# A graph network with 3 of 16 edge blocks fetched by TensorE in place of 4

## The chip, the core and the metric

The kernel runs on one core of one Trainium2 chip. The metric is the device time of the program in microseconds (us). The kernel before took 7107.48 us, the median of three runs (7106.24 to 7463.31).

## The reference, cut to what matters

The input is a graph of 6250 nodes with 64 channels and 200000 edges, sorted by destination. Three GATv2 attention layers with 4 heads are followed by one GIN-like layer with edge attributes, batch statistics over the nodes and two small matrix products.

```python
h = jnp.maximum(_layernorm(x, axis=-1), 0.0)
# three times:
xl = (x @ Wl).reshape(N, H, O)
xr = (x @ Wr).reshape(N, H, O)
s = leaky_relu(xl[src] + xr[dst], 0.2)
e = einsum('eho,ho->eh', s, a)
m = segment_max(e, dst); ex = exp(e - m[dst]); denom = segment_sum(ex, dst)
out = segment_sum(xl[src] * (ex / (denom[dst] + 1e-16))[:, :, None], dst)
# then, once:
msg = relu(x[src] + edge_attr @ W_edge.T + b_edge)
agg = segment_sum(msg, dst)
# W1, batch norm over the nodes, relu, W2, and both residual sums
```

The part that matters here is `xl[src]` (and `x[src]` in the last layer): for every edge, one row of 68 or 64 floats, chosen by the edge's source.

## The kernel before, in words

The edges are padded to 128 x 1568. Partition p holds 1568 edges in a row, and a turn (G = 16) takes 16 of them from every partition, so there are TURNS = 98 turns in each of four stages: three attention layers and the linear stage. A "block" is one edge per partition, 128 edges. Turns come in pairs; k, 0 or 1, is the turn's parity and picks the double buffers (`xl`, `idx`, `mark`, `hot`, `staged`).

The source rows of a turn's 16 blocks come in two ways. POOL gathers GD = 12 blocks from the table `xl_table` in HBM by indirect DMA, one DMA a block (`turn_gathers`, L454 to L459, the gather at L440). TensorE fetches the other GE = 4: the table also lies in SBUF, cut into two parts that sum to it (`xl_part`), and a one-hot matrix times the table picks groups of seven rows. A block takes 7 x 2 = 14 matmuls (L525) into its own PSUM bank of `pG`. VectorE then selects one row of seven by three predicated copies (`select_rows`, L1008, L1011, L1014), with masks that ScalarE copies for each turn (`turn_masks`). ScalarE copies the selected rows into `xl` (`rows_copied`). The blocks of TensorE are dealt in two shares, `SHARES`, q = 0 and 1, of two blocks each; each has its own semaphores for "one-hot widened" (`s_wide`), "gathered" (`s_pg`), "selected" (`s_sel`) and "copied" (`s_rows`).

The one-hots are bf16 in `staged`. In layer 1 VectorE builds those of turn t+2 in turn t from codes (`build_one_hot`, L995, seven instructions), and SyncE stores them to HBM in `hots`; in all later stages SyncE loads them back (`load_hot`, L353). ScalarE widens them to 32 bits into `hot` (`widen`, L653): one wait for the one-hots of the buffer, then for each share a wait for TensorE to have done with the old share, and a copy.

The order of the work on every engine is written out by hand, in each engine's block; each runs its own instructions in order, and semaphores tie them. An attention turn t on VectorE (L1055): add of `xl` and `xr` (L1065, waits for the rows of both shares and for all POOL gathers of the turn), the score (L1068, L1070), four small steps to `wf_arg` (L1078), select of share 0 of turn t+1, the weighted rows `v_g` (L1091, which frees the `xl` buffer for POOL), in layer 1 the build for t+2, the scan of `xr` for t+1 (L1030, L1035), select of share 1 of t+1, and the scan of the sums of turn t-1 (L1042). That last scan waits in `scan_sums` for `s_out`: ScalarE must have handed out the sums before, since it overwrites them.

ScalarE's turn (L691): copies and exponentials for the sums of t-1, marks, masks, the exponential of the weights, `spread_same`, the row copy of share 0, two small copies (`e_in`, `neg_h`), `hand_out` (a copy into `turn_out` of about 2.1 us and a DMA to `state_rows`), `widen` of both shares for t+2, and the row copy of share 1. The linear turn (L793) ends with `hand_out_linear` and `widen`. All plain ScalarE copies have the line of their helper, L616, and are told apart by their tiles.

SyncE's turn (`attention_loads`, L356): wait for the scan of `xr`, load the marks of t+2; wait for the turn's gathers, load the indices of t+2; wait for the widening of turn t, load the one-hots of t+2. POOL's turn: wait until `v_g` (in the linear stage L1209) has released the buffer two turns back, wait for the indices, then the gathers.

Of the kernel before, what the change touches and what calls it, by code (L numbers as in the profile page):

```python
# [30 lines left out]
F32 = mybir.dt.float32  # L31
BF16 = mybir.dt.bfloat16
F32R = mybir.dt.float32r
# [3 lines left out]
P = 128  # L37
N, C, H, O = 6250, 64, 4, 16
E, KE = 200000, 16
LAYERS = 3  # L40
# [1 line left out]
J = 1568  # L42
TURNS = J // G
PAIRS = TURNS // 2
SHARES = ((0, 2), (2, 4))
GE = SHARES[-1][1]
GD = G - GE
EP = P * J
B = 49
# [23 lines left out]
def build(nc, t):  # L73
    with ExitStack() as ctx:
        def sb(name, shape, dt=F32):
            return ctx.enter_context(nc.sbuf_tensor("sb_" + name, shape, dt))
# [30 lines left out]
        last_edge = sb("last_edge", [P, B], I32)  # L107
        first_edge = sb("first_edge", [P, B], I32)
        with ExitStack() as early:
            hot_f = [early.enter_context(nc.sbuf_tensor(f"sb_hot_f{k}", [P, HOT], F32)) for k in range(2)]  # L110
            wide = early.enter_context(nc.sbuf_tensor("sb_wide", [P, 2 * NB + 256], F32))
        hot = [sb(f"hot{k}", [P, GB, EC], F32R) for k in range(2)]
        xl_parts = sb("xl_parts", [P, PARTS, B * TW], F32R)
        xl_part = [xl_parts[:, k, :] for k in range(PARTS)]
        sb("wide_rest", [P, 2 * NB + 256 - PARTS * B * TW])
# [498 lines left out]
        def _(act):  # L614
            def copy(out, in_):
                return act.activation(out, in_, ACT.Copy)  # L616
# [13 lines left out]
            def rows_copied(selected, used, q, k):  # L630

                act.wait_ge(s_sel[q], selected)
                act.wait_ge(s_used[k], used)
                lo, hi = SHARES[q]
                copy(xl[:, k, GD + lo:GD + hi, :], pG[:, lo:hi, 0:TW]).then_inc(s_rows[q], 1)
# [14 lines left out]
                act.wait_ge(s_mark[k], marked)  # L650
                copy(xr[:, :, 1:G], mark[:, k, 1:G, :].rearrange("p g c -> p c g")).then_inc(s_xrin, 1)

            def widen(ready, filled, used, k):  # L653

                act.wait_ge(ready[k], filled)
                act.sem_inc(s_passed, 1)
                for q, (lo, hi) in enumerate(SHARES):
                    act.wait_ge(s_pg[q], used)
                    act.sem_inc(s_passed, 1)
                    copy(hot[k][:, :, lo * P:hi * P], staged[k][:, :, lo * P:hi * P]).then_inc(s_wide[q], 1)  # L660

            def hand_out_max(stored, k):

# [27 lines left out]
            def attention_turn(l, i, k, first=False, second=False, last=False, fresh=False, widened=True):  # L691
# [25 lines left out]
                if last:  # L717
                    sums_factors().then_inc(s_v, 1)
                    act.wait_ge(s_v, turn_all + 1)
                    act.sem_inc(s_f, 1)  # L720
                else:
                    spread_same(turn_all + 1, turn + 1)
                    rows_copied(turn_all + 2, use + k, 0, 1 - k)
                    copy(e_in[:, 0, :, 0:1], m_run[:, k, :, G:G1])
                    spread_neg(turn + 1)
                if not first and not second and not last:
                    hand_out(l * TURNS + (2 * i + (k - 1)), turn - 2, k)
                if not last:
                    if widened and fresh:
                        widen(s_hot, i + 2, turn_all + 1, k)  # L730
                    elif widened:
                        widen(s_hot_in, (l * PAIRS + i) * 16 - (PAIRS - 2) * 16, turn_all + 1, k)
                    rows_copied(turn_all + 2, use + k, 1, 1 - k)

            def attention_layer(l, fresh):
# [16 lines left out]
                turn_marks((l * PAIRS + 1) * 16, 0)  # L752
                if fresh:
                    act.wait_ge(s_filled, 16 * (4 + J // B))
                    widen(s_hot, 1, 0, 0)
                else:
                    widen(s_hot_in, (l - 1) * (PAIRS * 16) + 16, l * TURNS, 0)
                act.wait_ge(s_parts, (l + 1) * GROUPS)
                act.sem_inc(s_passed, 1)
                act.wait_ge(s_tab_l, (l + 1) * (16 * GROUPS))  # L760
                act.sem_inc(s_passed, 1)
                if fresh:
                    widen(s_hot, 1, 0, 1)
                else:
                    widen(s_hot_in, (l - 1) * (PAIRS * 16) + 16, l * TURNS, 1)
                for q in range(len(SHARES)):
                    rows_copied(l * TURNS + 1, l * PAIRS, q, 0)
                attention_turn(l, 0, 0, first=True, fresh=fresh)
# [24 lines left out]
            def linear_turn(i, k, first=False, last=False):  # L793
                use = i + LAYERS * PAIRS
                turn = 2 * i + k
                turn_all = 2 * i + (k + LAYERS * TURNS)
                act.wait_ge(s_sel[0], turn_all)
                act.wait_ge(s_sel[1], turn_all)
                turn_masks(turn, k)
                rows_copied(turn_all + 1, use, 0, k)  # L800
                rows_copied(turn_all + 1, use, 1, k)
                act.wait_ge(s_sums, turn_all)
                copy(same_half.rearrange("p (c g) -> p c g", g=G1), same[:, bass.ds(turn, 1), :].to_broadcast([P, C // 2, G1]))
                copy(v_lin[:, :, 0:1], lin_run[:, :, G:G1]).then_inc(s_same, 1)
                act.wait_ge(s_lin, turn + 1)
                act.activation(v_lin[:, :, 1:G1], s[:].rearrange("p g c -> p c g"), ACT.Relu).then_inc(s_lin_relu, 1)  # L806
                if not first:
                    hand_out_linear(turn_all, (use + k - 1) * 16, turn - 1, 1 - k)
                if not last:
                    widen(s_hot_in, i * 16 + ((LAYERS - 1) * PAIRS + 2) * 16, turn_all + 1, k)  # L810

            widen(s_hot_in, (LAYERS - 1) * (PAIRS * 16) + 16, LAYERS * TURNS, 0)
            act.wait_ge(s_gin, 4)
            act.wait_ge(s_parts, (LAYERS + 1) * GROUPS)
            act.wait_ge(s_tab_l, 16 * (LAYERS * GROUPS + 1))
            widen(s_hot_in, (LAYERS - 1) * (PAIRS * 16) + 16, LAYERS * TURNS, 1)
            linear_turn(0, 0, first=True)
            linear_turn(0, 1)
            with act.Fori(1, PAIRS - 1) as i:
# [492 lines left out]
```

## Time and profile before

| | |
|---|---|
| median of the runs | 7107.48 us |
| the profiled execution's own time | 7109.76 us |
| its span | 7107.9 us |
| TensorE matmuls, busy | 5494.7 us (77%) |
| VectorE | 5030.0 us (71%) |
| POOL | 4862.6 us (68%) |
| ScalarE | 4615.8 us (65%) |
| mean granted clock of TensorE | 0.905 |

The busy times are of one profiled execution, over its span. No engine is busy all the time; the stages differ, so a share of the whole span is a mean over stages with different limits. Read by time, layer 1 lies at 260 to 1958 us of the span, layer 2 at 2106 to 3666, layer 3 at 3806 to 5371 and the linear stage at 5490 to 6981. Idle time of POOL named "issue" is time in which it waited for nothing that the profile shows. The one-hots of a turn are 896 KB, loaded 294 times.

### The profile page before, as it was taken

The numbers are of one execution on the slowest core, as the hardware profiler recorded it, in microseconds if no ns is written. First come the engines' busy times: TensorE is split into PE (matmuls) and PEld (weight loads), VectorE is DVE, ScalarE is ACT, GpSimd is POOL, SyncE is SP. The second block draws the span as 40 slices with busy tenths as digits, with TensorE's granted clock in tenths as the row PEclk, the third lists the DMA queues.
The fourth block names the chain that finished last, engine by engine and source line by source line (L and its number), as shares of the span: only waits on it lengthen the run. The fifth ranks groups of instructions, "written<-read, shape, count | busy, mean of one in ns | idle before, by whom it ended". The sixth has DMA issues, their size and how long they took to land.

```text
span 7107.9 us, 91913 instructions
## 1 busy us (share of the span) xinstructions
PE 5494.7 (77%) x22976; PEld 4554.0 (64%) x22976; DVE 5030.0 (71%) x7373; ACT 4615.8 (65%) x6093; POOL 4862.6 (68%) x5111
## 2 busy tenths in 40 slices
PE   0578878878738888888855888888882999999995
PEld 0466666666637776777644777776771777777773
DVE  6588888888828888888865888888885434433442
ACT  0477777777727777777754777777772555555553
POOL 2666666666567777777767777777774777777774
PEclk9988898988859999999977999999996999999996
DMA  8345444444425445544533455445542444444441
GB/s 344 108 151 155 147 152 153 147 153 152 145 64 158 154 153 157 160 153 153 156 114 100 153 156 160 154 153 157 160 153 61 130 131 132 135 134 131 129 134 45
DMA packets 419825, 1018.62 MB, mean 143 GB/s; under 512 B 162514, under 2 KB 195268, under 8 KB 415446
## 3 DMA queue, kind: packets, MB, share of 16 engines
q1 hardware_dynamic: 194242, 560.85, 22.9%
q0 software_dynamic: 164208, 181.25, 14.2%
q10 hardware_dynamic: 61348, 276.27, 9.5%
q14 instruction: 23, 0.19, 0.0%
q8 instruction: 4, 0.07, 0.0%
HBM read 633.43 MB, written 384.49 MB: 143 GB/s over the span
## 4 chain that ended last, share of the span: by engine, by line
issue 25%; DVE 24%; ACT 22%; PE 18%; POOL 5%; ACTq 2%; DMA 2%; DVEq 1%; SPq 0%; POOLq 0%
PE pG L525 17%; DVE sb_s_run L1042 8%; ACT sb_turn_out L616 7%; ACT sb_v_in L616 6%; ACT sb_hot L616 5%; DVE pG L1008 5%; DVE pG L1011 4%; DVE sb_wide L995 3%; POOL sb_hot_f L440 3%; POOL marks L444 2%; DVE sb_s L1207 1%; ACT pB L686 1%; DVE pG L1014 1%; DVE sb_XR L949 1%; ACT sb_pick_turn L616 1%
## 5 line engine op out<-in xcount | busy, mean ns | idle before, releaser
L525 PE MATMUL pG<-sb_xl_parts,sb_hot 128*128 128x476 f32 x21952 | 5159.1, 397 | 1197.9 <-ACT sb_hot L616 984.1
L440 POOL DMA_INDIRECT sb_xl<-xl_table,sb_idx x4704 | 4466.6, 950 | 1814.9 <-issue 1416.4
L525 PEld LDWEIGHTS pG<-sb_xl_parts,sb_hot 128*128 128x128 f32 x21952 | 4355.5, 200 | 2041.9 <-issue 1378.8
L616 ACT ACTIVATE sb_hot<-sb_wide 128x1792 fp32r<-128x1792 bf16 x784 | 1288.0, 1691 | 319.4 <-ACT sb_turn_out L616 221.3
L1008 DVE COPY_PREDICATED pG<-sb_pick_turn,pG 128x408 f32<-128x408 int32 x784 | 455.5, 581 | 1160.3 <-ACT sb_pick_turn L616 1012.5
L1042 DVE TENSOR_TENSOR_SCAN sb_s_run<-pB,sb_v_in 128x544 f32<-128x544 f32 (+1 forms) x784 | 1008.5, 1328 | 10.3 <-ACT sb_turn_out L616 10.0
L616 ACT ACTIVATE sb_turn_out<-sb_s_run 128x1088 f32<-128x1088 f32 (+1 forms) x392 | 831.9, 2122 | 8.8 <-DVE sb_s_run L1042 8.8
L616 ACT ACTIVATE sb_xl<-pG 128x136 f32<-128x136 f32 (+2 forms) x826 | 239.6, 292 | 781.1 <-DVE pG L1014 699.2
L1035 DVE TENSOR_TENSOR_SCAN pB<-sb_same_c,pB 128x1024 f32<-128x1024 f32 x294 | 674.7, 2295 | 10.2
L616 ACT ACTIVATE sb_v_in<-sb_v_g 128x1024 f32<-128x1024 f32 x291 | 599.8, 2061 | 0.0
L616 ACT ACTIVATE pB<-sb_mark 128x960 f32<-128x960 f32 x294 | 562.9, 1915 | 55.9 <-ACT sb_xr_carry L616 53.8
L1011 DVE COPY_PREDICATED pG<-sb_pick_turn,pG 128x272 f32<-128x272 int32 x784 | 350.2, 447 | 118.6 <-DVE pG L1008 88.3
L1068 DVE SCALAR_TENSOR_TENSOR sb_lr<-sb_s,pB 128x1024 f32<-128x1024 f32 x294 | 359.0, 1221 | 98.4 <-ACT pB L686 98.1
L616 ACT ACTIVATE sb_same_c<-sb_same 128x960 f32 (+1 forms) x294 | 303.7, 1033 | 161.9 <-DVE sb_xr_carry L1109 109.8
L616 ACT ACTIVATE sb_turn_out<-sb_m_run 128x64 f32<-128x64 f32 x294 | 92.9, 316 | 485.4 <-DVE sb_s_run L1042 483.7
L1070 DVE TENSOR_REDUCE sb_e_in<-sb_lr 128x64 f32<-128x1024 f32 x294 | 359.2, 1222 | 10.1
L1065 DVE TENSOR_TENSOR sb_s<-sb_xl,pB 128x1024 f32<-128x1024 f32 x294 | 351.4, 1195 | 3.3 <-ACT sb_xl L616 3.2
L1091 DVE TENSOR_TENSOR sb_v_g<-sb_xl,pB 128x1024 f32<-128x1024 f32 x291 | 353.3, 1214 | 0.2 <-issue 0.2
L1014 DVE COPY_PREDICATED pG<-sb_pick_turn,pG 128x136 f32<-128x136 int32 x784 | 238.7, 304 | 114.1
L806 ACT ACTIVATE sb_v_in<-sb_s 128x1024 f32<-128x1024 f32 x98 | 201.4, 2055 | 14.6 <-DVE sb_s L1207 1.7
L995 DVE TENSOR_SCALAR sb_wide<-sb_wide,sb_code_no 128x512 bf16<-128x512 int16 x686 | 202.9, 367 | 3.1 <-DMA sb_wide<-codes 3.1
L536 PE MATMUL pG<-sb_ident,sb_h 128*64 128x128 f32 x147 | 35.3, 418 | 214.6 <-DVE sb_h L871 140.2
(201 smaller groups left out, 2600.0 us busy)
## 6 DMA issues: line engine op xcount, KB each, us to landing
sb_wide<-hots SPq DMA_DIRECT2D x294, 896.0 KB
state_rows<-sb_turn_out ACTq DMA_DIRECT2D x294, 576.0 KB
sb_mark<-marks SPq DMA_DIRECT2D x294, 512.0 KB, 5.3
hots<-sb_wide SPq DMA_DIRECT2D x98, 896.0 KB, 5.1
sb_xl<-xl_table,sb_idx POOLq DMA_INDIRECT x4704
marks<-sb_hot_f ACTq DMA_DIRECT2D x32, 1568.0 KB
agg_rows<-sb_turn_out ACTq DMA_DIRECT2D x98, 512.0 KB
sb_wide<-codes SPq DMA_DIRECT2D x98, 128.0 KB, 6.1
```

The lines of the kernel that those rows point to most:

```text
L440: return pool.indirect_dma_start(out=dst, out_offset=None, in_=table, in_offset=bass.IndirectOffsetOnAxis(ap=index, axis=0))
L525: product = pe.matmul(pG[:, a, 0:GB * TW], hot[k][:, m, a * P:(a + 1) * P], xl_part[part][:, m * GB * TW:(m + 1) * GB * TW], start=(m == 0 ...
L616: return act.activation(out, in_, ACT.Copy)
L995: ins = ts(staged[k][:, m, :], code[k], code_no[:, m:m + 1], None, ALU.is_equal)
L1008: dve.copy_predicated(rows[:, :, 0:3 * TW], over(mask[0], 3 * TW), rows[:, :, 4 * TW:7 * TW]).then_inc(s_pick, 1)
L1011: dve.copy_predicated(rows[:, :, 0:2 * TW], over(mask[1], 2 * TW), rows[:, :, 2 * TW:4 * TW]).then_inc(s_pick, 1)
L1035: dve.tensor_tensor_scan(xr_flat, same_c[:].rearrange(flat3), xr_flat, 0.0, ALU.mult, ALU.add).then_inc(s_xr, 1)
L1042: ins = dve.tensor_tensor_scan(s_run[:, lo:hi, :].rearrange(flat3), factors[:, 0:n], v_in[:, lo:hi, :].rearrange(flat3), 0.0, ALU.mult, AL ...
L1065: tt(s[:], xl[:, k, :, 0:C], xr.rearrange("p c g -> p g c"), ALU.add).then_inc(s_added, 1)
L1068: done(dve.scalar_tensor_tensor(out=lr[:], in0=s[:], scalar=0.0, in1=blocks(a_turn, G), op0=ALU.max, op1=ALU.mult)); last()
L1070: done(red(e_turn.rearrange("p h g -> p g h"), lr[:].rearrange("p g (h o) -> p g h o", h=H), AX.X, ALU.add)); last()
L1091: tt(v_g[:].rearrange("p g (h o) -> p g h o", h=H), xl_heads, weights, ALU.mult).then_inc(s_used[k], 1)
```

## The change

TensorE's second share shrinks from two blocks to one, so `SHARES` is ((0, 2), (2, 3)), GE = 3 and GD = 13: POOL issues 13 gathers a turn, TensorE 42 matmuls for 56, in all four stages. One-hots, codes, masks and the selects of share 1 get narrower with it; buffers that other tensors share keep their size by `max`. In attention turns ScalarE widens each share on its own, right behind its row copy of that place: share 0 behind the row copy of share 0 and ahead of `e_in`, `neg_h` and `hand_out`; share 1 ahead of the row copy of share 1, behind `hand_out`, as before. Each share now has its own wait for the one-hots. In the linear stage and at the starts of stages `widen_both` does both shares in the old place.

```diff
@@ -42,7 +42,7 @@
 J = 1568
 TURNS = J // G
 PAIRS = TURNS // 2
-SHARES = ((0, 2), (2, 4))
+SHARES = ((0, 2), (2, 3))
 GE = SHARES[-1][1]
 GD = G - GE
 EP = P * J
@@ -107,9 +107,10 @@
         last_edge = sb("last_edge", [P, B], I32)
         first_edge = sb("first_edge", [P, B], I32)
         with ExitStack() as early:
-            hot_f = [early.enter_context(nc.sbuf_tensor(f"sb_hot_f{k}", [P, HOT], F32)) for k in range(2)]
+            hot_f = [early.enter_context(nc.sbuf_tensor(f"sb_hot_f{k}", [P, max(HOT, B * ROW)], F32)) for k in range(2)]
             wide = early.enter_context(nc.sbuf_tensor("sb_wide", [P, 2 * NB + 256], F32))
-        hot = [sb(f"hot{k}", [P, GB, EC], F32R) for k in range(2)]
+        hot_flat = [sb(f"hot{k}", [P, max(HOT, B * ROW)], F32R)[:, 0:HOT] for k in range(2)]
+        hot = [hot_flat[k].rearrange("p (m e) -> p m e", m=GB) for k in range(2)]
         xl_parts = sb("xl_parts", [P, PARTS, B * TW], F32R)
         xl_part = [xl_parts[:, k, :] for k in range(PARTS)]
         sb("wide_rest", [P, 2 * NB + 256 - PARTS * B * TW])
@@ -650,14 +651,24 @@
                 act.wait_ge(s_mark[k], marked)
                 copy(xr[:, :, 1:G], mark[:, k, 1:G, :].rearrange("p g c -> p c g")).then_inc(s_xrin, 1)
 
-            def widen(ready, filled, used, k):
+            def widen(ready, filled, used, k, q):
 
                 act.wait_ge(ready[k], filled)
                 act.sem_inc(s_passed, 1)
-                for q, (lo, hi) in enumerate(SHARES):
-                    act.wait_ge(s_pg[q], used)
-                    act.sem_inc(s_passed, 1)
-                    copy(hot[k][:, :, lo * P:hi * P], staged[k][:, :, lo * P:hi * P]).then_inc(s_wide[q], 1)
+                act.wait_ge(s_pg[q], used)
+                act.sem_inc(s_passed, 1)
+                lo, hi = SHARES[q]
+                copy(hot[k][:, :, lo * P:hi * P], staged[k][:, :, lo * P:hi * P]).then_inc(s_wide[q], 1)
+
+            def widen_both(ready, filled, used, k):
+                for q in range(len(SHARES)):
+                    widen(ready, filled, used, k, q)
+
+            def widen_turn(l, i, k, q, fresh):
+                if fresh:
+                    widen(s_hot, i + 2, l * TURNS + 2 * i + (k + 1), k, q)
+                else:
+                    widen(s_hot_in, (l * PAIRS + i) * 16 - (PAIRS - 2) * 16, l * TURNS + 2 * i + (k + 1), k, q)
 
             def hand_out_max(stored, k):
 
@@ -721,15 +732,15 @@
                 else:
                     spread_same(turn_all + 1, turn + 1)
                     rows_copied(turn_all + 2, use + k, 0, 1 - k)
+                    if widened:
+                        widen_turn(l, i, k, 0, fresh)
                     copy(e_in[:, 0, :, 0:1], m_run[:, k, :, G:G1])
                     spread_neg(turn + 1)
                 if not first and not second and not last:
                     hand_out(l * TURNS + (2 * i + (k - 1)), turn - 2, k)
                 if not last:
-                    if widened and fresh:
-                        widen(s_hot, i + 2, turn_all + 1, k)
-                    elif widened:
-                        widen(s_hot_in, (l * PAIRS + i) * 16 - (PAIRS - 2) * 16, turn_all + 1, k)
+                    if widened:
+                        widen_turn(l, i, k, 1, fresh)
                     rows_copied(turn_all + 2, use + k, 1, 1 - k)
 
             def attention_layer(l, fresh):
@@ -752,17 +763,17 @@
                 turn_marks((l * PAIRS + 1) * 16, 0)
                 if fresh:
                     act.wait_ge(s_filled, 16 * (4 + J // B))
-                    widen(s_hot, 1, 0, 0)
+                    widen_both(s_hot, 1, 0, 0)
                 else:
-                    widen(s_hot_in, (l - 1) * (PAIRS * 16) + 16, l * TURNS, 0)
+                    widen_both(s_hot_in, (l - 1) * (PAIRS * 16) + 16, l * TURNS, 0)
                 act.wait_ge(s_parts, (l + 1) * GROUPS)
                 act.sem_inc(s_passed, 1)
                 act.wait_ge(s_tab_l, (l + 1) * (16 * GROUPS))
                 act.sem_inc(s_passed, 1)
                 if fresh:
-                    widen(s_hot, 1, 0, 1)
+                    widen_both(s_hot, 1, 0, 1)
                 else:
-                    widen(s_hot_in, (l - 1) * (PAIRS * 16) + 16, l * TURNS, 1)
+                    widen_both(s_hot_in, (l - 1) * (PAIRS * 16) + 16, l * TURNS, 1)
                 for q in range(len(SHARES)):
                     rows_copied(l * TURNS + 1, l * PAIRS, q, 0)
                 attention_turn(l, 0, 0, first=True, fresh=fresh)
@@ -807,13 +818,13 @@
                 if not first:
                     hand_out_linear(turn_all, (use + k - 1) * 16, turn - 1, 1 - k)
                 if not last:
-                    widen(s_hot_in, i * 16 + ((LAYERS - 1) * PAIRS + 2) * 16, turn_all + 1, k)
-
-            widen(s_hot_in, (LAYERS - 1) * (PAIRS * 16) + 16, LAYERS * TURNS, 0)
+                    widen_both(s_hot_in, i * 16 + ((LAYERS - 1) * PAIRS + 2) * 16, turn_all + 1, k)
+
+            widen_both(s_hot_in, (LAYERS - 1) * (PAIRS * 16) + 16, LAYERS * TURNS, 0)
             act.wait_ge(s_gin, 4)
             act.wait_ge(s_parts, (LAYERS + 1) * GROUPS)
             act.wait_ge(s_tab_l, 16 * (LAYERS * GROUPS + 1))
-            widen(s_hot_in, (LAYERS - 1) * (PAIRS * 16) + 16, LAYERS * TURNS, 1)
+            widen_both(s_hot_in, (LAYERS - 1) * (PAIRS * 16) + 16, LAYERS * TURNS, 1)
             linear_turn(0, 0, first=True)
             linear_turn(0, 1)
             with act.Fori(1, PAIRS - 1) as i:
```

## Rows read from the trace of the kernel before

**Rows 1.** The page's first line: the span of the profiled execution.

```profile
span 7107.9 us, 91913 instructions
```

**Rows 2.** Groups: POOL gathers in 500:1700, 2300:3500, 4000:5200, 5600:6900; busy, mean ns, idle, releasers.

```profile
L440 POOL DMA_INDIRECT sb_xl<-xl_table,sb_idx x839 | 801.5, 955 | 399.4 <-issue 234.5 <-DVE sb_v_g L1091 165.0
...
L440 POOL DMA_INDIRECT sb_xl<-xl_table,sb_idx x913 | 865.0, 947 | 335.5 <-issue 267.5 <-DVE sb_v_g L1091 68.0
...
L440 POOL DMA_INDIRECT sb_xl<-xl_table,sb_idx x913 | 864.9, 947 | 336.7 <-issue 267.1 <-DVE sb_v_g L1091 69.7
...
L440 POOL DMA_INDIRECT sb_xl<-xl_table,sb_idx x1036 | 980.1, 946 | 321.5 <-issue 317.8 <-DVEq L1209 3.7
```

**Rows 3.** Timeline, POOL, layer 2: start, length, what, idle before; ten gathers left out.

```profile
2902.08 0.95 POOL L440 DMA_INDIRECT sb_xl<-xl_table,sb_idx  x1 [1.44 <-DVE sb_v_g L1091]
...
2915.84 0.94 POOL L440 DMA_INDIRECT sb_xl<-xl_table,sb_idx  x1 [0.30 <-issue]
...
2918.42 0.95 POOL L440 DMA_INDIRECT sb_xl<-xl_table,sb_idx  x1 [1.64 <-DVE sb_v_g L1091]
```

**Rows 4.** Timeline, a turn of layer 1: build, widening of both shares, sums, next add.

```profile
1009.19 2.07 DVE L995 TENSOR_SCALAR sb_wide<-sb_wide,sb_code_no 128x512 bf16<-128x512 int16 x7
...
1011.55 3.29 ACT L616 ACTIVATE sb_hot<-sb_wide 128x1792 fp32r<-128x1792 bf16 x2 [0.78 <-DVE sb_wide L995]
...
1015.21 2.60 DVE L1042 TENSOR_TENSOR_SCAN sb_s_run<-pB,sb_v_in 128x612 f32<-128x612 f32 x2
...
1017.74 1.20 DVE L1065 TENSOR_TENSOR sb_s<-sb_xl,pB 128x1024 f32<-128x1024 f32 x1
```

**Rows 5.** Windows: stretch, its length, busy us (instructions) by engine, granted clock, DMA share, GB/s.

```profile
2905.00:2921.00 16.00, 12.35 (x56) 10.46 (x56) 13.79 (x20) 12.14 (x18) 11.01 (x13) 1.00 0.48 144
2921.00:2937.00 16.00, 13.90 (x56) 11.66 (x56) 13.61 (x19) 13.25 (x19) 12.23 (x13) 0.89 0.55 173
6214.00:6229.00 15.00, 14.07 (x60) 11.22 (x60) 6.03 (x10) 8.79 (x9) 11.34 (x13) 1.00 0.47 130
```

**Rows 6.** Timeline, first and last gathers and last adds of layer 2 and the linear stage.

```profile
2098.31 0.96 POOL L440 DMA_INDIRECT sb_xl<-xl_table,sb_idx  x1 [0.30 <-issue]
...
3641.42 0.95 POOL L440 DMA_INDIRECT sb_xl<-xl_table,sb_idx  x1 [0.30 <-issue]
...
3643.85 0.33 SPq L350 DMA_DIRECT2D sb_idx<-src_edges  x1
...
3649.26 1.19 DVE L1065 TENSOR_TENSOR sb_s<-sb_xl,pB 128x1024 f32<-128x1024 f32 x1
...
5482.83 1.16 POOL L440 DMA_INDIRECT sb_xl<-xl_table,sb_idx  x1 [36.77 <-issue]
...
6961.62 0.95 POOL L440 DMA_INDIRECT sb_xl<-xl_table,sb_idx  x1 [0.30 <-issue]
...
6973.89 1.20 DVE L1207 TENSOR_TENSOR sb_s<-sb_xl,pB 128x1024 f32<-128x1024 f32 x1
```

**Rows 7.** Cost groups of the page: the widening, and the select's widest and narrowest copy.

```profile
L616 ACT ACTIVATE sb_hot<-sb_wide 128x1792 fp32r<-128x1792 bf16 x784 | 1288.0, 1691 | 319.4 <-ACT sb_turn_out L616 221.3
...
L1008 DVE COPY_PREDICATED pG<-sb_pick_turn,pG 128x408 f32<-128x408 int32 x784 | 455.5, 581 | 1160.3 <-ACT sb_pick_turn L616 1012.5
...
L1014 DVE COPY_PREDICATED pG<-sb_pick_turn,pG 128x136 f32<-128x136 int32 x784 | 238.7, 304 | 114.1
```

**Rows 8.** Timeline, one turn of layer 2: add, e_in, hand-out, sums, next add.

```profile
2908.64 1.19 DVE L1065 TENSOR_TENSOR sb_s<-sb_xl,pB 128x1024 f32<-128x1024 f32 x1
...
2916.65 0.20 ACT L616 ACTIVATE sb_e_in<-sb_m_run 128x4 f32<-128x4 f32 x1
...
2916.90 2.13 ACT L616 ACTIVATE sb_turn_out<-sb_s_run 128x1088 f32<-128x1088 f32 x1
...
2921.56 2.61 DVE L1042 TENSOR_TENSOR_SCAN sb_s_run<-pB,sb_v_in 128x612 f32<-128x612 f32 x2
...
2924.09 1.19 DVE L1065 TENSOR_TENSOR sb_s<-sb_xl,pB 128x1024 f32<-128x1024 f32 x1
```

## The prediction

> **What bounds the kernel now.** Times are microseconds. The profiled execution spans 7107.9 [rows 1]. I read the cost groups of the page first. TensorE's 21952 matmuls and POOL's 4704 row gathers are both above 60% of the span and neither fills it, so the four stages have to be read apart. Each has 98 turns.
>
> The POOL groups of a stretch of each stage [rows 2] tell them apart. In the linear stage, 1036 gathers take 980.1 busy and 321.5 idle, all but 3.7 of it "issue": 1301.6 of 1300, so POOL is full. A gather is 0.95 busy and 0.30 of its own issue, 1.251 from start to start over eleven [rows 3]. Twelve make 15.01, and a turn lasts 1300/(1036/12) = 15.06. POOL sets this stage to within 0.05 a turn.
>
> In attention layers 2 and 3 a turn is 1200/(913/12) = 15.77. POOL waits there for VectorE's release of a row buffer (L1091), 68.0 in 76 turns [rows 2], so it is full to 0.9 a turn. In layer 1 a turn is 1200/(839/12) = 17.16, and POOL waits 165.0 for the same release, 2.4 a turn. Layer 1 has VectorE's building of one-hots (L995) in each turn [rows 4], and POOL is slack.
>
> TensorE's fetch is 12.35 a turn at a granted clock of 1.00 (2.4 GHz), and 3.65 of that 16.0 stretch are idle. Behind this gap the next fetch took 13.90 with a mean clock of 0.89 [rows 5]. It holds up some turns of layers 2 and 3 at the select L1008.
>
> **The change, part by part.**
>
> *A 13th gather a turn.* POOL needs 13 x 1.251 + 0.05 = 16.31 [rows 2, 3]. This is a floor for every turn of all stages: the gather is issued on the engine that had 0.05 to 0.9 free in three of them. The first-to-last gather distance becomes 98 x 16.31 - 1.25 = 1597.1.
>
> Layer 2 has 1543.1 now (2098.31 to 3641.42) [rows 6], so +54.0. Behind the last gather VectorE's add comes 7.84 later today (3649.26), since its own loop lags. With POOL the pacer it comes when the rows have landed: SyncE's index load, which waits for the same semaphore, goes at 3643.85, 2.43 behind the gather [rows 6], so some 2.5. That gives 5.3 back: +48.7. Layer 3 has the same POOL group to 0.1% [rows 2], so I take +48.7 for it.
>
> The linear stage has 1478.8 (5482.83 to 6961.62), 4.2 of it a slow start above 98 x 15.06 - 1.25; the start stays. So 1601.3, +122.5, and its last add, 12.3 behind the last gather today, comes 2.5 behind it: 9.8 back, +112.7 [rows 6].
>
> *14 matmuls a turn fewer.* 12.35 x 42/56 = 9.3. In layers 2 and 3 it ends the waits of L1008 for TensorE, in the linear stage it shortens a loop that has another pacer. Worth nothing where POOL sets the turn. Its cover is POOL's 16.31.
>
> The side effect is a longer gap. The clock fell behind a gap of 3.65, which cost 13.90 - 12.35 = 1.55 in that turn [rows 5]. Gaps of 5 to 7 will be the rule, so I price a turn at 9.3 + 1.6 = 10.9, against 16.31. At the low clock (1.2 GHz) throughout, twice 9.3 or 18.6, it would be the bound; that is in a rival below. "TensorE: Matmul & The Clock Gate", section HAM oscillation — how this bites in real kernels, in the Trainium skill, warns of such gaps between bursts: each burst starts cold. By that rule alone the change would give back part of TensorE's saving in every turn; the 0.89 row agrees, and the sum is as without it, since TensorE is off the path.
>
> *Selects and masks.* The second share's three predicated copies go from 2 blocks to 1. The 408-wide form takes 581 ns and the 136-wide 304, about 1.02 ns an element [rows 7]: 204, 136 and 68 wide take 373, 304 and 235 against 581, 442 and 304, so 0.42 less a turn on VectorE. The mask copy and the 68-wide row copy on ScalarE save under 0.1.
>
> *Building one-hots in layer 1* goes from 512 to 384 columns, seven instructions, 2.07 now [rows 4]. It is proportional at best: 0.52 less. At worst nothing.
>
> *Widening.* The second share is 896 elements for 1792: 1.69 [rows 7] becomes about 0.85 if proportional, never more than now. The first share keeps its 1.69 and moves ahead of the small copies and of the hand-out of the last turn's sums (L670). Queued behind it now: e_in, neg_h, the 2.1 hand-out, the store's issue on ScalarE's queue, the second widen. VectorE's sums (L1042) wait for the hand-out. ScalarE also gets one more wait and increment a turn, 0.1 at most by the small copies' steps [rows 8].
>
> In layers 2 and 3 today the hand-out starts at 2916.90, 0.25 behind e_in, and ends at 2919.0; the sums start at 2921.56 [rows 8]. Moved by 1.7 the hand-out ends at 2920.8, while VectorE would be ready at 2921.56 - 0.42 = 2921.14. No wait, 0.3 in hand. VectorE's loop, 15.45 here (2908.64 to 2924.09), comes to about 15.0. It waits for POOL, 1.3 a turn.
>
> In layer 1 the moved widen needs the one-hots of this same turn. Build ends at 1011.26 - 0.52 = 1010.74. ScalarE widens from 1010.84 to 1011.04 on, 1.69, then 0.15 to the hand-out, 2.15 for it (L670 as in layer 2), 0.1 to VectorE: sums start at 1014.94 to 1015.14. VectorE alone would be there at 1015.21 - 0.52 - 0.42 = 1014.27. It saves 0.94 and waits 0.7 to 0.9 of it away [rows 4]. Net 0.07 to 0.27 less; I take 0.17. So 16.99 a turn, above POOL's 16.31. 98 x 0.17 = 17 off, 1.3 on for the first turn's extra gather: -15.
>
> *Buffer release and loads.* POOL starts a turn when VectorE has released the buffer two turns back. That came 9.8 behind the add L1065 (2908.64 to 2918.42) [rows 3, 8]. With adds 2.5 behind the last gather, it comes at 12.3, and POOL wants it at 16.3. Cover 4.0. One-hot loads shrink from 896 KB to 672 KB, issued right behind the index load, some 7 ahead of the first widen. SyncE's order is untouched. I cost both at nothing; if a load is late, VectorE has 1.3 in hand and POOL 4.0 behind that.
>
> *Prologue and boundaries*: smaller codes and one row of tables less. Nothing, as DMAs end those waits; within 1 either way.
>
> **Sum.** -15 + 48.7 + 48.7 + 112.7 = +195. On the profiled execution's 7109.76 (its span and 1.9 around it) that is 7305; the median shown is 2.3 below that execution, so 7303, 2.7% slower.
>
> **Rivals.**
>
> 1. *Layer 1 loses its ScalarE wait.* If the widen, hand-out and sums overlap better than in my walk, layer 1 falls to POOL's floor, 16.31 for 17.16: -83 for my -15, so 7235. It is where all doubt about a gain lies. Against it: the order on ScalarE is strict, and build, widen, hand-out, sums is one chain. 0.09.
>
> 2. *Layer 1 grows, or ScalarE's order costs in the others too.* The build does not shrink and the widen starts late: +0.5 a turn in layer 1, +66 with my -15 gone: 7369. The cold clock throughout belongs here with a larger price: linear TensorE 18.6 + 1.7 for the edge products (14.07 less 12.35 [rows 5]) = 20.3, 4 above POOL, +392, near 7695. Against it: the clock came back within the burst [rows 5]. 0.12, of which the clock is 0.02.
>
> 3. *Faster: the extra gather costs nothing.* This is a mechanism at one place, POOL's queue: if the 0.30 "issue" and part of the 0.95 were waiting on something shared by the turn and not by the gather, POOL would still need about 15.0, and the loops of VectorE and ScalarE would set the pace: 15.0 for 15.77 in layers 2 and 3 (-151), 15.06 - 0.42 - 0.85 = 13.8 in the linear stage (-123, its floor unless POOL holds it at 15.06), layer 1 -15. That is 7110 - 289 = 6821, or 6944 with POOL at 15.06. It decides from a 13th gather that costs below 0.7: 15.06 + 0.7 = 15.77, today's turn of layer 2. Against it, the equal 1.25 steps in every stage. 0.03. "DMA: Bandwidth & Descriptors" in the Trainium skill, section Anatomy of one DMA — SWDGE (gpsimd) path, calls descriptor generation small, with many to be emitted before it shows, and puts the cost in completion, which the next gather would hide. By that rule the 13th would be near free; the trace disagrees, with 1.25 of POOL for each of 4704 gathers, all of it before the landing.
>
> 4. *The change doesn't do what it says.* The early widen could wait so long (for a load, or the build) that it sits where it was. Then TensorE starts as before, and POOL's 16.31 still holds three stages; layer 1 gains up to 0.5 a turn since nothing is in front of the hand-out: about 7270. Counted in the forecast's range.
>
> **Numbers.** Forecast with its neighbours (7250 to 7340) 0.76, rival 1 0.09, rival 2 0.12, rival 3 0.03. About 2%, 142, is what a measurement can tell from no change; the line is 7250. Slower: 0.76 + 0.12 = 0.88; within 2%: 0.09; faster: 0.03. The range goes from rival 1's 7235 to rival 2's 7370.
>
> **What would show it.** POOL in all stages but layer 1: 1.25 steps with no wait for L1091, turns of 16.3. The adds L1065 and L1207 waiting for gathers (DMA), where none does now. In layer 1: turns near 17.0, the L1042 scan waiting about 0.8 for ScalarE's hand-out, the first widen waiting for the build. TensorE: 42 matmuls a turn, gaps of 5 and more, and mean clocks of 0.9 and less. I am wrong if gathers pitch under 1.2, if layer 1's sums do not wait, or if the linear stage is not some 113 longer.

## The result and the profile after

The changed kernel takes 7293.28 us, the median of eight runs (7292.68 to 7293.92), against 7108.08 before (eight runs there too). One of those eight took 7463.31, in a slower state of the chip, and the ratio leaves it out. The ratio is 1.026, with a 95% interval of 1.025 to 1.028. The forecast was 7303, or 195 us more; it came out 185 more. The page of the changed kernel has these lines: the span, busy time by engine, POOL's busy tenths and the granted clock by slice, and the head of the chain that ended last, by engine and by line.

```profile
span 7282.0 us, 81721 instructions
...
PE 4756.4 (65%) x17488; PEld 3884.0 (53%) x17488; DVE 4867.9 (67%) x7373; ACT 4338.4 (60%) x6093; POOL 5209.7 (72%) x5503
...
POOL 2777777777577777777767777777766777777774
PEclk9987787787668888888857888888876888888885
...
POOL 46%; issue 26%; DVE 12%; ACT 9%; DMA 6%; DVEq 1%; PE 0%; ACTq 0%; POOLq 0%; SPq 0%
POOL sb_xl L441 42%; DMA sb_xl<-xl_table,sb_idx 4%; ACT sb_turn_out L617 3%; ACT sb_v_in L617 3%; DVE sb_s_run L1053 3%; POOL sb_hot_f L441 3%; DVE sb_wide L1006 2%; POOL marks L445 2%; DVE pG L1019 1%; DMA sb_idx<-src_edges 1%; DVE sb_XR L960 1%; DVE pG L1022 1%; ACT pB L697 1%; DVE sb_v_g L1102 1%; DVE sb_e_in L1081 1%
```

The same line of the kernel before:

```profile
issue 25%; DVE 24%; ACT 22%; PE 18%; POOL 5%; ACTq 2%; DMA 2%; DVEq 1%; SPq 0%; POOLq 0%
```

There the chain was 24% VectorE, 22% ScalarE and 18% TensorE with 5% POOL. Now 46% of it is POOL, nearly all of that in the row gathers (L441, which was L440). TensorE lost 738 us of busy time and left the chain. The POOL groups in a stretch of each stage answer to [rows 2] (busy, mean ns, idle before, releasers):

```profile
L441 POOL DMA_INDIRECT sb_xl<-xl_table,sb_idx x915 | 863.4, 944 | 338.1 <-issue 257.5 <-DVE sb_v_g L1102 80.6
...
L441 POOL DMA_INDIRECT sb_xl<-xl_table,sb_idx x961 | 907.9, 945 | 292.9 <-issue 286.1 <-DVE sb_v_g L1102 6.7
...
L441 POOL DMA_INDIRECT sb_xl<-xl_table,sb_idx x961 | 907.8, 945 | 292.9 <-issue 284.3 <-DVE sb_v_g L1102 8.5
...
L441 POOL DMA_INDIRECT sb_xl<-xl_table,sb_idx x1042 | 983.3, 944 | 317.6 <-issue 316.3 <-DVEq L1220 1.2
```

In layers 2 and 3 the wait for VectorE's release has shrunk from 68.0 and 69.7 to 6.7 and 8.5 of 1200 us: a turn is 1200/(961/13) = 16.23 and POOL is full. The linear stage is as full as before, with 13 gathers a turn: 1300/(1042/13) = 16.22. Layer 1 still waits for the release, 80.6 where it was 165.0, in turns of 1200/(915/13) = 17.05.

A turn of layer 2 in the changed kernel's timeline (start, length, engine, line, idle before), against [rows 8]:

```profile
2902.04 1.22 DVE L1076 TENSOR_TENSOR sb_s<-sb_xl,pB 128x1024 f32<-128x1024 f32 x1 [2.25 <-DMA sb_xl<-xl_table,sb_idx]
...
2908.91 1.69 ACT L617 ACTIVATE sb_hot<-sb_wide 128x1792 fp32r<-128x1792 bf16 x1
...
2910.75 2.11 ACT L617 ACTIVATE sb_turn_out<-sb_s_run 128x1088 f32<-128x1088 f32 x1
...
2913.42 2.61 DVE L1053 TENSOR_TENSOR_SCAN sb_s_run<-pB,sb_v_in 128x612 f32<-128x612 f32 x2
...
2918.48 1.22 DVE L1076 TENSOR_TENSOR sb_s<-sb_xl,pB 128x1024 f32<-128x1024 f32 x1 [2.45 <-DMA sb_xl<-xl_table,sb_idx]
```

The add L1076 now waits 2.25 and 2.45 for rows to land, which none did before. The hand-out sits behind the first widen, as priced, ends at 2912.86, and the sums start at 2913.42 without a wait for it. VectorE's select ended later, at 2913.4. In layer 1, against [rows 4]:

```profile
1003.43 1.70 DVE L1006 TENSOR_SCALAR sb_wide<-sb_wide,sb_code_no 128x384 bf16<-128x384 int16 x7
...
1005.33 1.70 ACT L617 ACTIVATE sb_hot<-sb_wide 128x1792 fp32r<-128x1792 bf16 x1 [2.62 <-DVE sb_wide L1006]
...
1007.18 2.11 ACT L617 ACTIVATE sb_turn_out<-sb_s_run 128x1088 f32<-128x1088 f32 x1
...
1007.57 0.35 DVE L1019 COPY_PREDICATED pG<-sb_pick_turn,pG 128x204 f32<-128x204 int32 x1
...
1009.32 2.61 DVE L1053 TENSOR_TENSOR_SCAN sb_s_run<-pB,sb_v_in 128x612 f32<-128x612 f32 x2 [0.56 <-ACT sb_turn_out L617]
...
1011.85 1.20 DVE L1076 TENSOR_TENSOR sb_s<-sb_xl,pB 128x1024 f32<-128x1024 f32 x1
```

Here ScalarE stands idle for 2.62 until the build is done, widens, hands out, and the sums wait 0.56 for that. Over the stretch of 1200 us of layer 1, the waits of the changed kernel (engine, what for, us, times, longest):

```profile
ACT sb_hot L617 <- DVE sb_wide L1006: 183.3, 70, 2.6
...
DVE sb_s_run L1053 <- ACT sb_turn_out L617: 41.8, 70, 0.6
```

Per turn that is 2.6 for the build and 0.6 for the hand-out.

First and last gathers and the last adds of layer 2 and the linear stage, against [rows 6]:

```profile
2086.58 0.96 POOL L441 DMA_INDIRECT sb_xl<-xl_table,sb_idx  x1 [0.30 <-issue]
...
3677.22 0.94 POOL L441 DMA_INDIRECT sb_xl<-xl_table,sb_idx  x1 [0.31 <-issue]
...
3679.72 0.33 SPq L351 DMA_DIRECT2D sb_idx<-src_edges  x1
...
3679.82 1.22 DVE L1076 TENSOR_TENSOR sb_s<-sb_xl,pB 128x1024 f32<-128x1024 f32 x1 [0.55 <-DMA sb_xl<-xl_table,sb_idx]
...
5553.85 1.14 POOL L441 DMA_INDIRECT sb_xl<-xl_table,sb_idx  x1 [36.82 <-issue]
...
7145.76 0.94 POOL L441 DMA_INDIRECT sb_xl<-xl_table,sb_idx  x1 [0.30 <-issue]
...
7148.43 1.22 DVE L1218 TENSOR_TENSOR sb_s<-sb_xl,pB 128x1024 f32<-128x1024 f32 x1 [5.04 <-DMA sb_xl<-xl_table,sb_idx]
```

From the first gather to the last, layer 2 takes 1590.6 (forecast 1597.1), the linear stage 1591.9 (forecast 1601.3). The adds come 2.60 and 2.67 behind the last gather, where they came 7.84 and 12.27 behind it.

Windows of the changed kernel, against [rows 5] (busy us of PE, PEld, DVE, ACT, POOL; then the granted clock, DMA share, GB/s):

```profile
2899.00:2915.00 16.00, 11.52 (x44) 9.54 (x43) 12.87 (x19) 11.84 (x17) 12.04 (x14) 0.82 0.48 131
2915.00:2931.00 16.00, 11.62 (x43) 9.66 (x42) 12.65 (x18) 11.75 (x17) 12.23 (x13) 0.83 0.49 138
6214.00:6230.00 16.00, 13.34 (x50) 10.06 (x48) 5.87 (x9) 7.82 (x10) 12.04 (x14) 0.89 0.40 110
```

The mean granted clock is 0.82 and 0.83 in turns of layer 2 where it was 1.00 or 0.89. TensorE is idle for 4.4 to 4.5 of each 16.0. A stretch of 16.0 is not a whole turn and catches 43 or 44 matmuls, so here is the long stretch of layer 2, first of the kernel before, then of the changed one:

```profile
2300.00:3500.00 1200.00, 1007.77 (x4262) 850.04 (x4261) 1021.68 (x1370) 947.03 (x1296) 864.49 (x913) 0.93 0.50 156
2300.00:3500.00 1200.00, 837.43 (x3103) 697.95 (x3103) 969.08 (x1331) 879.05 (x1258) 907.31 (x961) 0.82 0.50 139
```

At 1200/16.23 = 73.9 turns that is 42 matmuls in 11.3 a turn, with 4.9 idle.

Stage lengths, from the profiled executions of all kernels. Layer 1 counts from the start of the span to VectorE's copy of the last sums (`fin_s`), each other stage from one such copy to the next, the tail from there to the end:

| kernel | layer 1 | layer 2 | layer 3 | linear | tail | median, timed |
|---|---|---|---|---|---|---|
| before | 1958.4 | 1706.2 | 1706.3 | 1610.7 | 126.3 | 7108.1 |
| changed | 1947.0 | 1747.6 | 1747.4 | 1714.2 | 125.8 | 7293.3 |
| order alone | 1986.3 | 1660.6 | 1659.9 | 1607.1 | 125.1 | 7040.8 |
| split alone | 1890.7 | 1747.2 | 1747.2 | 1713.9 | 126.0 | 7226.3 |
| before, one idle gather more | 1959.7 | 1747.3 | 1747.4 | 1714.0 | 126.2 | 7295.2 |
| changed, 12 gathers | 1944.2 | 1626.8 | 1627.4 | 1592.0 | 125.7 | 6919.2 |
| changed, 11 gathers | 1946.3 | 1624.6 | 1625.2 | 1492.8 | 125.7 | 6816.9 |
| order in layers 2 and 3 | 1960.2 | 1660.4 | 1660.2 | 1608.1 | 126.1 | 7017.5 |
| changed, once more | 1948.5 | 1747.4 | 1748.3 | 1714.2 | 125.8 | 7287.0 |

### The profile page after: what moved, and what is told of

Same layout as the page of the kernel before. It is cut to its first block, busy times and chain, and to the rows that moved or that the text cites. A ratio compares the mean times of both kernels' runs of the same rounds, so it can differ in the third digit from the quotient of the medians.

```text
span 7282.0 us, 81721 instructions
## 1 busy us (share of the span) xinstructions
PE 4756.4 (65%) x17488; PEld 3884.0 (53%) x17488; DVE 4867.9 (67%) x7373; ACT 4338.4 (60%) x6093; POOL 5209.7 (72%) x5503
## 4 chain that ended last, share of the span: by engine, by line
POOL 46%; issue 26%; DVE 12%; ACT 9%; DMA 6%; DVEq 1%; PE 0%; ACTq 0%; POOLq 0%; SPq 0%
POOL sb_xl L441 42%; DMA sb_xl<-xl_table,sb_idx 4%; ACT sb_turn_out L617 3%; ACT sb_v_in L617 3%; DVE sb_s_run L1053 3%; POOL sb_hot_f L441 3%; DVE sb_wide L1006 2%; POOL marks L445 2%; DVE pG L1019 1%; DMA sb_idx<-src_edges 1%; DVE sb_XR L960 1%; DVE pG L1022 1%; ACT pB L697 1%; DVE sb_v_g L1102 1%; DVE sb_e_in L1081 1%
## 5 line engine op out<-in xcount | busy, mean ns | idle before, releaser
L441 POOL DMA_INDIRECT sb_xl<-xl_table,sb_idx x5096 | 4814.8, 945 | 1666.3 <-issue 1541.6
L526 PE MATMUL pG<-sb_xl_parts,sb_hot 128*128 128x476 f32 x16464 | 4420.3, 436 | 2100.4 <-ACT sb_hot L617 1646.1
L526 PEld LDWEIGHTS pG<-sb_xl_parts,sb_hot 128*128 128x128 f32 x16464 | 3686.1, 227 | 2874.8 <-issue 2286.3
L617 ACT ACTIVATE sb_hot<-sb_wide 128x1792 fp32r<-128x1792 bf16 (+1 forms) x784 | 1025.5, 1321 | 550.0 <-DVE sb_wide L1006 252.7
L1019 DVE COPY_PREDICATED pG<-sb_pick_turn,pG 128x408 f32<-128x408 int32 (+1 forms) x784 | 369.7, 472 | 856.0 <-ACT sb_pick_turn L617 815.3
L1076 DVE TENSOR_TENSOR sb_s<-sb_xl,pB 128x1024 f32<-128x1024 f32 x294 | 356.5, 1213 | 437.9 <-DMA sb_xl<-xl_table,sb_idx 436.2
L617 ACT ACTIVATE sb_xl<-pG 128x136 f32<-128x136 f32 (+3 forms) x826 | 215.0, 263 | 582.1 <-DVE pG L1025 500.5
L1022 DVE COPY_PREDICATED pG<-sb_pick_turn,pG 128x272 f32<-128x272 int32 (+1 forms) x784 | 294.4, 375 | 118.5 <-DVE pG L1019 88.2
L1025 DVE COPY_PREDICATED pG<-sb_pick_turn,pG 128x136 f32<-128x136 int32 (+1 forms) x784 | 210.7, 269 | 114.3
L1218 DVE TENSOR_TENSOR sb_s<-sb_xl,pB 128x1024 f32<-128x1024 f32 x98 | 119.7, 1221 | 213.6 <-DMA sb_xl<-xl_table,sb_idx 213.6
L727 ACT ACTIVATE pB<-sb_wf_arg 128x64 f32<-128x64 f32 x294 | 65.1, 222 | 241.9 <-DVE sb_wf_arg L1089 241.7
```

What stands on the lines that cost most here:

```text
L441: return pool.indirect_dma_start(out=dst, out_offset=None, in_=table, in_offset=bass.IndirectOffsetOnAxis(ap=index, axis=0))
L526: product = pe.matmul(pG[:, a, 0:GB * TW], hot[k][:, m, a * P:(a + 1) * P], xl_part[part][:, m * GB * TW:(m + 1) * GB * TW], start=(m == 0 ...
L1019: dve.copy_predicated(rows[:, :, 0:3 * TW], over(mask[0], 3 * TW), rows[:, :, 4 * TW:7 * TW]).then_inc(s_pick, 1)
L1022: dve.copy_predicated(rows[:, :, 0:2 * TW], over(mask[1], 2 * TW), rows[:, :, 2 * TW:4 * TW]).then_inc(s_pick, 1)
L1025: dve.copy_predicated(rows[:, :, 0:TW], over(mask[2], TW), rows[:, :, TW:2 * TW]).then_inc(s_sel[q], 1)
L1076: tt(s[:], xl[:, k, :, 0:C], xr.rearrange("p c g -> p g c"), ALU.add).then_inc(s_added, 1)
```

## The experiments

The first four ran beside one another (before there: 7106.22), the last three likewise (before there: 7109.79).

**The price of the 13th gather by itself.** The kernel before, with one gather a turn more, into a buffer that nobody reads; all waits for `s_xl` count it.

```diff
                 for j in blocks:
                     gather(xl[:, k, j, :], xl_table, idx[:, k, j:j + 1]).then_inc(s_xl[k], 16)
+                gather(spare[:, k, :], xl_table, idx[:, k, GD:GD + 1]).then_inc(s_xl[k], 16)
```

> The kernel before with one more gather a turn, into a buffer nobody reads; TensorE and ScalarE untouched. Theory (each gather is 1.25 us of POOL, and POOL paces three stages): layers 2 and 3 +42 to +49 each, the linear stage +104 to +113, layer 1 (turn 17.16, POOL needs 16.3) nothing: 7300 to 7315. Rival (a further gather is nearly free, the descriptor work hides behind the landing): 7108 to 7130. Rival (TensorE's colder clock or the order cost the time): 7108 too.

7295.2, ratio 1.026 (1.025 to 1.028): the whole slowdown of the changed kernel, with TensorE's four blocks and ScalarE's order as they were. By stage it gives +1.3, +41.1, +41.1 and +103.3. Its waits in 1200 us of layer 2, then its window (clock and busy times as above):

```profile
POOL sb_xl L441 <- issue: 270.3, 887, 0.3
...
DVE sb_s L1067 <- DMA sb_spare<-xl_table,sb_idx: 133.2, 74, 2.2
```

```profile
2300.00:3500.00 1200.00, 992.75 (x4122) 837.19 (x4121) 996.80 (x1330) 931.75 (x1258) 907.42 (x961) 0.92 0.52 153
```

POOL never waits for VectorE there, and VectorE waits for the spare rows. The granted clock is 0.92, near the 0.93 of the kernel before, not near the changed kernel's 0.82, and yet layers 2 and 3 and the linear stage are as long as the changed kernel's to 0.3. So a gather that carries nothing costs as much as one that replaces 14 matmuls. The rival of the nearly free gather is out, and with it the clock as a cause.

**ScalarE's order alone.** Four blocks on TensorE, twelve gathers, the new order; the edit is to the changed kernel.

```diff
-SHARES = ((0, 2), (2, 3))
+SHARES = ((0, 2), (2, 4))
```

> TensorE keeps 4 blocks and POOL 12 gathers; only ScalarE's order is the new one (share 0 widened ahead of the hand-out). Theory (POOL's gathers carry the whole slowdown): layers 2 and 3 lose the turns in which VectorE waited for TensorE, since TensorE starts some 3 us earlier: turns of about 15.4 for 15.77, -73. Layer 1 pays for the order: the build ends where it did, widen 1.7, hand-out 2.15, sums 0.2 to 0.3 later, +24. Linear stage unchanged. About 7060. Rival (the new order is what costs): between 7150 and 7300, and VectorE waits for the hand-out in layers 2 and 3 too.

7040.8, ratio 0.991 (0.989 to 0.992), 0.9% faster than before. Layer 1 is 27.9 longer, layers 2 and 3 are 45.6 and 46.4 shorter. The POOL group in 1200 us of layer 2, to be read against the second line of [rows 2]:

```profile
L441 POOL DMA_INDIRECT sb_xl<-xl_table,sb_idx x941 | 891.8, 948 | 308.7 <-issue 308.7
```

A turn is 1200/(941/12) = 15.3 for 15.77, 0.3 above what twelve gathers need, and the wait for `v_g` is gone. Waits in 1200 us of layer 1:

```profile
ACT sb_hot L617 <- DVE sb_wide L1006: 206.3, 69, 3.0
...
DVE sb_s_run L1053 <- ACT sb_turn_out L617: 9.2, 43, 0.3
...
DVE sb_s L1076 <- ACT sb_xl L617: 4.9, 32, 0.2
```

ScalarE waits 3.0 a turn for the build. What VectorE loses directly is small, 9.2 for the hand-out and 4.9 for the row copy that the second widen delays; together that is 0.2 a turn. The two sit in one loop of ScalarE and VectorE (build, widen, hand-out, widen, row copy, add), and the turn is 0.28 longer; where the rest of the 0.28 lies was not shown. The expectation had priced the first of these waits only: +24 for a measured +28. In layers 2 and 3 it had been too careful, -73 for -92.

**The split alone.** Three blocks, 13 gathers, the old order, again as an edit to the changed kernel.

```diff
                     rows_copied(turn_all + 2, use + k, 0, 1 - k)
-                    if widened:
-                        widen_turn(l, i, k, 0, fresh)
                     copy(e_in[:, 0, :, 0:1], m_run[:, k, :, G:G1])
...
                     if widened:
+                        widen_turn(l, i, k, 0, fresh)
                         widen_turn(l, i, k, 1, fresh)
```

> TensorE 3 blocks, POOL 13 gathers; ScalarE's order is the old one (both shares widened behind the hand-out). Theory: three stages stay at POOL's 16.3 a turn; in layer 1 the 0.6 wait of the sums for the hand-out goes, turns of 16.4 for 17.05, about 60 less than the changed kernel: 7234. Rival (the early widen is needed, since TensorE starts late without it): as slow as the changed kernel or slower, 7293 and up. Rival (the order is what costs the 185): about 7110.

7226.3, ratio 1.017 (1.015 to 1.018). Against the changed kernel, layer 1 is 56.3 shorter and the other stages are equal to 0.4. Layer 1's POOL group:

```profile
L441 POOL DMA_INDIRECT sb_xl<-xl_table,sb_idx x949 | 899.6, 948 | 301.0 <-issue 297.0 <-DVE sb_v_g L1101 4.0
```

Turns of 1200/(949/13) = 16.4, with 4.0 of waiting for the release in all: layer 1 has come within 0.2 of POOL's 16.2. It has not become POOL's stage, though. VectorE's add sat idle for nothing in that stretch, where in layers 2 and 3 it waits 2.2 a turn for rows (the add's group from 500 to 1700 us: busy, mean ns, idle before):

```profile
L1075 DVE TENSOR_TENSOR sb_s<-sb_xl,pB 128x1024 f32<-128x1024 f32 x73 | 87.3, 1196 | 0.0
```

So VectorE's own loop still sets layer 1, just above POOL's floor. This is nearly rival 1 of the prediction, made real by another edit: layer 1 is 68 shorter than before, for the rival's 83. It also shows that in the changed kernel the new order gives nothing where POOL is full, and costs 56 where it is not.

**Taking gathers away from the changed kernel.** One block of rows (then two) is left out, and zeros stand in its place; all else is the changed kernel. One of the places of the edit (the waits for `s_xl` count 12 too):

```diff
-                        turn_gathers(l * PAIRS + i, k, range(GD))
+                        turn_gathers(l * PAIRS + i, k, range(12))
```

> The changed kernel with 12 of its 13 gathers: one block of rows is left out (zeros stand in its place), all else as changed, TensorE 3 blocks. Theory: POOL's floor falls to 15.05 a turn in three stages, which is about VectorE's own loop in layers 2 and 3 (15.0), layer 1 stays near 17.0: 294 turns by 1.2 less, 6935 to 6960. Rival (TensorE's colder clock or the order set the turns): 7293. The TensorE clock should stay at 0.8.

6919.2, ratio 0.974 (0.972 to 0.975), a little below the expected 6935. Layers 2 and 3 fall by 121 and 120, the linear stage by 122, that is 1.22 to 1.25 a turn for one gather. The POOL group of layer 2, and two of its waits:

```profile
L441 POOL DMA_INDIRECT sb_xl<-xl_table,sb_idx x961 | 908.1, 945 | 292.9 <-issue 292.6 <-DVE sb_v_g L1103 0.3
```

```profile
DVE sb_s L1077 <- DMA sb_xl<-xl_table,sb_idx: 61.9, 76, 1.1
...
DVE pG L1020 <- ACT sb_pick_turn L617: 15.3, 40, 0.8
```

> The changed kernel with 11 of its 13 gathers: two blocks of rows are left out (zeros in their place). With 12, POOL still set layers 2 and 3 and the linear stage (12 x 1.25 = 15.0 a turn), and VectorE waited 0.8 a turn for rows in layer 2. Theory: POOL's floor is now 13.75; layers 2 and 3 come to VectorE's own loop, 14.2 to 14.4, the linear stage to 13.8 to 14.1, layer 1 stays at 17.0: 6919 - 196 x 0.7 - 98 x 1.0 = 6670 to 6700, with VectorE free of waits for rows. Rival (something else, such as TensorE at its lower clock, already holds these stages at 15): 6900 to 6919.

6816.9, ratio 0.959 (0.957 to 0.961), where 6670 to 6700 was expected: a miss. The linear stage did what was expected (99 less). Layers 2 and 3 moved by 2. The rival had said that something else holds all three stages at 15; for these two it was right, and the question is what. Their waits in 1200 us of layer 2:

```profile
PE pG L526 <- ACT sb_hot L617: 304.1, 80, 5.8
...
POOL sb_xl L441 <- DVE sb_v_g L1103: 120.3, 80, 1.7
...
DVE pG L1020 <- ACT sb_pick_turn L617: 61.3, 80, 0.8
...
DVE sb_lr L1080 <- ACT pB L697: 30.0, 81, 0.5
```

POOL waits for VectorE again, 1.5 a turn, so VectorE's and ScalarE's loop is 15.0 a turn, as the prediction had worked out. TensorE at its lower clock (0.84 in this stretch) is not what holds it: TensorE waits 3.8 a turn for widened one-hots, and VectorE never waits for TensorE there. The 61.9 of waits for rows with 12 gathers was no room. By the order of the work, ScalarE had already copied the masks and made the factors of the last turn when the add came late, and those waits (15.3 at the select there, 61.3 here; 1.5 at L1080 there, 30.0 here) come back as the add gets early.

**The order only where it is free.** The kernel before with share 0 widened early in layers 2 and 3 alone. As an edit to the changed kernel:

```diff
-SHARES = ((0, 2), (2, 3))
+SHARES = ((0, 2), (2, 4))
...
-                    if widened:
+                    if widened and not fresh:
                         widen_turn(l, i, k, 0, fresh)
...
                     if widened:
+                        if fresh:
+                            widen_turn(l, i, k, 0, fresh)
                         widen_turn(l, i, k, 1, fresh)
```

> TensorE 4 blocks, POOL 12 gathers as before; the early widening of share 0 only in layers 2 and 3, the old order in layer 1. Theory: layer 1 as before (the order alone made it 28 longer there), layers 2 and 3 46 shorter each: 7041 - 28 = 7013. Rival (layer 1's loss came from another part of the edit, such as the second wait for the one-hots): 7041.

7017.5, ratio 0.987 (0.986 to 0.989): the fastest kernel of this study that computes the whole, 92 below the one before. Layer 1 is back at 1960.2, layers 2 and 3 keep their 46. The second wait for the one-hots is still there in layer 1, so it is not what cost the 28: that rival is out. POOL groups of 1200 us of layers 1 and 2:

```profile
L441 POOL DMA_INDIRECT sb_xl<-xl_table,sb_idx x838 | 799.4, 954 | 401.0 <-issue 234.0 <-DVE sb_v_g L1104 167.0
...
L441 POOL DMA_INDIRECT sb_xl<-xl_table,sb_idx x942 | 892.7, 948 | 309.1 <-issue 309.1
```

**The changed kernel once more.**

> The changed kernel once more, unaltered, for a second profile: its profiled execution was 9.5 us shorter than its timed runs, with gathers 1.248 apart where the kernel before had 1.251. Theory (the step of a gather varies by some ns from execution to execution, and 5096 gathers in a row show it): time near 7293, and if this profiled execution is near 7293 its steps are near 1.250 to 1.251 us. Rival (profiling shortens this kernel): 7284 under profile again.

7287.0, ratio 1.025 (1.023 to 1.027), and its profiled execution took 7286.0. The profiled execution of the first comparison took 7283.8, for timed runs of 7293.3. So the 9.5 of the first is no fixed price of profiling: the second profile is 1 below its timed runs. The medians of the two comparisons differ by 6. Neither the theory (7293) nor the rival (7284) gave the number. Between the two profiles the gather's step is the same: from first to last gather layer 2 takes 1590.8 here (2088.12 to 3678.88) and took 1590.6. Why the timed runs of the first comparison were slower stays open, as none of them has a profile.

## Why the prediction was right

**The 13th gather at 1.25, on a full engine.** Right, and shown by adding it alone (+189) and by taking it away (-366 between the profiled executions). The size was 0.4% high. The forecast had 16.31 a turn and 1597.1 from first to last gather; it was 1590.6 and, with the slow start of the linear stage, 1591.9. In layer 2 that is a step of 1.2495 with turn overhead. The step of 1.251 read in one turn of layer 2 was a little too long, and so was the 0.05 added to it. In the linear stage the 4.2 taken for a slow start was too much: the first five gathers start over 7.67 us in the changed kernel (5553.85 to 5561.52), 2.7 more than four steps, as they did before (5482.83 to 5490.52); the other 1.5 belonged to the steps. That is 6.5 in each of two layers and 9.4 in the linear stage: layers 2 and 3 gave +41.4 and +41.1 for +48.7, the linear stage +103.5 for +112.7.

**The lag of the last add.** Forecast 2.5 behind the last gather, measured 2.60 and 2.67. Right.

**Layer 1.** Forecast -15, measured -11.4, by the mechanism named: the moved widen waits for the build, the hand-out follows it, and the sums wait. The build shrank from 2.07 to 1.70, by 0.37 and not by 0.52. The narrower copies took 0.35, 0.30 and 0.23, as the interpolation had them. The wait for the hand-out was 0.6 a turn for 0.7 to 0.9. In 1200 us of layer 1 VectorE is busy for 1072.6 before and 1028.3 after, 15.34 and 14.61 a turn: it saved 0.73 for the forecast's 0.94. So both the saving and the wait were forecast too large, and part of the small miss of the sum is luck. The split alone shows what the wait and its loop cost, 56.

**TensorE.** Its 14 matmuls were worth nothing, as forecast: with the idle gather they are all still there, and the three stages that POOL sets have the changed kernel's lengths to 0.3. TensorE's fetch ended long before it was wanted (changed kernel, layer 2: start, length, engine, line, idle before):

```profile
2894.70 11.71 PE L526 MATMUL pG<-sb_xl_parts,sb_hot 128*128 128x476 f32 x42 [5.48 <-ACT sb_hot L617]
2910.89 12.13 PE L526 MATMUL pG<-sb_xl_parts,sb_hot 128*128 128x476 f32 x42 [4.49 <-ACT sb_hot L617]
```

The fetch that ends at 2906.41 has its second share selected at 2912.26. The term for its clock was mis-sized, 10.9 a turn for a measured 11.3, and the gaps are 4.9 a turn in the mean, for a forecast of 5 to 7. At 12 gathers the same fetch, at a mean clock of 0.83 over the execution, went with turns of 15.0, so the clock set no turn at 16.2. "TensorE: Matmul & The Clock Gate" in the Trainium skill, section HAM oscillation — how this bites in real kernels, says that such gaps make each burst start cold, and this trace agrees. Behind the gap of 4.49 the granted clock is 0.50, the lower of the two levels (1.2 GHz), and 1.00 again only in the second half of the fetch; the fetches from 2894.70 and 2927.40 start at 0.50 too:

```profile
2911.00:2912.00 1.00, 1.00 (x3) 0.87 (x4) 1.00 (x1) 1.00 (x1) 0.77 (x1) 0.50 0.27 35
...
2918.00:2919.00 1.00, 1.00 (x7) 0.85 (x6) 0.52 (x1) 1.00 (x1) 0.70 (x2) 1.00 0.14 22
```

In the kernel before, the fetch behind the gap of 3.65 did not start cold: it starts at 2921.81, the granted clock is 1.00 from 2921 to 2922, 0.81 in the next microsecond, and 0.50 from 2923 to 2926. The 0.89 that the prediction read there as agreement with the rule is the mean of the two.

**The rivals.** The free gather (rival 3) is refuted by the idle gather. "DMA: Bandwidth & Descriptors" in the Trainium skill, section Anatomy of one DMA — SWDGE (gpsimd) path, would have it that descriptor work hardly shows; here each indirect gather of 128 rows holds POOL for 1.25, and one more of them costs a full engine that much. Rival 1's floor in layer 1 is nearly reached, 16.4 a turn for 16.31, but needs the old order. Rival 2 did not occur. That the change does nothing (rival 4) is out too: the early widen in layers 2 and 3 starts right behind the row copy (2908.91), it only has nobody to serve. In layer 1 the widen does wait for the build, as rival 4 had it, but the hand-out stands behind it and waits too, so the gain that the rival named did not come.

By stage, the forecast's sum of 195 stands against 174.1 between the two profiled executions (-11.4 + 41.4 + 41.1 + 103.5 - 0.5) and 185.2 between the medians. The profiled execution of the changed kernel was 9.5 shorter than its timed runs, so the forecast is 10 too high by these medians and 21 too high by the stages; the second comparison gives 177 between its medians (7287.0 and 7109.8). That the first medians came within 10 is in part luck.

## What to carry to other kernels

Before work is moved from one engine to another, read each engine's free time stage by stage, its own issue time included: POOL was 68% busy over the span and had nothing free in the linear stage. A change that bundles a move of work with a new order should be run in its halves; here the split alone cost 120 and the order alone gave 65, and together the order cost another 57 (between the profiled executions; 67 between the medians of two comparisons): it served a wait that the split had already ended, and kept its price in layer 1. And a wait that ends late is not room to spare: other waits stand behind it and come back.

## What the runs showed of the hardware

An indirect gather of 128 rows of 272 bytes holds POOL for 0.94 to 0.96 us, with 0.30 to the next (a step of 1.25), whether its rows are used or not, and whether POOL has 11, 12 or 13 of them a turn. VectorE's comparison into bf16 (seven instructions of 512 columns, 2.07 us) took 1.70 us for seven of 384: 0.82 of the time for 0.75 of the columns.
